# A decoder layer on one core: routing inside the attention's batches, and expert rows that are normed and scattered straight to the output

**Profiler page.** One profiled execution on the slowest core, in us unless ns is written; L12 is line 12 of the kernel. 1 busy time (PEld: TensorE's weight loads), 2 busy tenths in 40 slices (PEclk: granted clock), 3 DMA queues, 4 the chain that ended last, 5 costly groups with the idle time before them and its releaser, 6 DMA issues.

```text
span 2919.1 us, 70614 instructions
## 1 busy us (share of the span) xinstructions
PE 2709.9 (93%) x28248; PEld 2289.5 (78%) x28248; DVE 1979.4 (68%) x3986; ACT 1718.3 (59%) x3422; POOL 2124.4 (73%) x1708
## 2 busy tenths in 40 slices
PE   5699999999999999999999999999999999997281
PEld 3588888888888888888888888888888888886250
DVE  6667777777777777777777777767777777774104
ACT  2367666666667666667666666667666667663020
POOL 2287787787787787787787778787778787776405
PEclk9699999999999999999999999999999999998595
DMA  3100000000000000000000000000000000000032
GB/s 98 47 9 18 9 20 7 20 9 7 20 9 18 9 20 7 20 9 19 9 20 8 8 20 7 20 9 18 9 20 7 20 9 8 8 9 19 25 94 65
DMA packets 89904, 57.73 MB, mean 20 GB/s; under 512 B 14806, under 2 KB 87211, under 8 KB 89586
## 3 DMA queue, kind: packets, MB, share of 16 engines
q1 hardware_dynamic: 87538, 49.42, 5.9%
q0 software_dynamic: 2048, 3.91, 0.5%
HBM read 44.93 MB, written 8.65 MB: 18 GB/s over the span
## 4 chain that ended last, share of the span: by engine, by line
PE 90%; issue 4%; POOL 3%; DVE 1%; ACT 1%; DMA 0%; POOLq 0%; DVEq 0%; SPq 0%; ACTq 0%
PE ps L1335 26%; PE ps L1366 24%; PE ps L1325 8%; PE ps L1316 4%; PE ps L1317 3%; PE ps L1318 3%; PE ps L1300 3%; PE ps L1301 3%; PE ps L1302 3%; PE ps L1375 3%; PE ps L1384 2%; PE ps L1307 2%; PE ps L1473 1%; PE ps L1480 1%; POOL prob_T L665 1%
## 5 line engine op out<-in xcount | busy, mean ns | idle before, releaser
L620 POOL TENSOR_TENSOR key_sums<-key_sums,prob_T 128x512 f32<-128x512 f32 (+1 forms) x1408 | 1811.1, 1286 | 162.1 <-ACT prob_T L783 1.3
L1013 DVE TENSOR_REDUCE mx<-ps 128x1 f32<-128x400 f32 (+1 forms) x2048 | 1061.4, 570 | 437.5 <-PE ps L1325 379.9
L783 ACT ACTIVATE prob_T<-ps 128x512 f32<-128x512 f32 x1536 | 833.5, 596 | 107.6 <-PE ps L1335 60.0
L1335 PE MATMUL ps<-shift,shift_w 64*128 64x256 f32 (+1 forms) x3328 | 775.1, 281 | 6.6 <-ACT shift L762 6.6
L1335 PE MATMUL ps<-q_hi,k_hi 64*128 64x256 f32 (+1 forms) x3328 | 769.0, 285 | 0.0
L1335 PE MATMUL ps<-q_lo,k_hi 64*128 64x256 f32 (+1 forms) x3328 | 746.1, 278 | 0.0
L1335 PE MATMUL ps<-q_hi,k_lo 64*128 64x256 f32 (+1 forms) x3328 | 745.7, 277 | 0.0
L1366 PE MATMUL ps<-prob_T,v_sb 128*64 128x256 f32 (+1 forms) x6656 | 740.5, 379 | 1.1 <-ACT prob_T L783 1.1
L1366 PEld LDWEIGHTS ps<-prob_T,v_sb 128*64 128x64 f32 (+1 forms) x6656 | 478.0, 137 | 242.1 <-ACT prob_T L783 2.0
L1335 PEld LDWEIGHTS ps<-shift,shift_w 64*128 64x128 f32 (+1 forms) x3328 | 573.2, 180 | 56.0 <-issue 56.0
L1335 PEld LDWEIGHTS ps<-q_lo,k_hi 64*128 64x128 f32 (+1 forms) x3328 | 555.9, 182 | 0.0
(11 more groups left out here) (172 smaller groups left out, 3355.1 us busy)
## 6 DMA issues: line engine op xcount, KB each, us to landing
shift_f<-row_shifts SPq DMA_DIRECT2D x256, 64.0 KB, 2.6
ctx_raw<-in_ctx_dram SPq DMA_DIRECT2D x16, 768.0 KB
row_shifts<-nm_T SPq DMA_DIRECT2D x512, 0.5 KB
tables<-in_L_ffn_W_dram SPq DMA_DIRECT2D x16, 256.0 KB, 3.2
slots_in<-zeros SPq DMA_DIRECT2D x32, 64.0 KB
xs<-in_x_dram SPq DMA_DIRECT2D x8, 256.0 KB, 3.0
xres<-in_x_dram SPq DMA_DIRECT2D x8, 256.0 KB, 3.0
v_sb<-slots_in SPq DMA_DIRECT2D x8, 256.0 KB, 2.7
```

The lines of the kernel that those rows point to most:

```text
L620: op = nc.gpsimd.tensor_tensor(acc[0:rows, :, :], acc[0:rows, :, :], prob_T[0:rows, :, k, :], ALU.add)
L783: nc.scalar.activation(prob_T[:, h, 2 * i - 2:2 * i, :].rearrange("p k t -> p (k t)"), ps[:, bank, :], ACT.Exp).then_inc(ring_act, 1)
L1013: v.tensor_reduce(mx[:, qt, h, c:c + 1], ps[:, at.bank("mx", r, c, qt, h), 0:WID[c]], AX.X, ALU.max).then_inc(ring_dve, 1)
L1335: return mm(ps[0:rows, bank, n * T:n * T + T], keys_part, query_part[lanes, :], start=(step == 0), stop=(step == 3))
```

**Old kernel.**

- time, median of 3 runs: 2920.29 us (2919.21 to 2920.5)
- time of the profiled execution: 2920.9 us
- span in that profile: 2919.1 us
- TensorE (PE) busy: 2709.9 us, 93%
- VectorE (DVE) busy: 1979.4 us, 68%
- ScalarE (ACT) busy: 1718.3 us, 59%
- GpSimd (POOL) busy: 2124.4 us, 73%
- share of TensorE in the chain of work that ended last: 90%

**Task.**

```python
def _L0_ffn_ref(x, Wr, W1, W2):
    cap = max(math.ceil(t * CAPACITY_FACTOR / E), 1)   # t = 4096, E = 8: 512
    xf = x.reshape(t, d)
    probs = jax.nn.softmax(xf.astype(jnp.float32) @ Wr, axis=-1)
    eidx = jnp.argmax(probs, axis=-1)
    p_tok = jnp.take_along_axis(probs, eidx[:, None], axis=1)[:, 0]
    onehot = jax.nn.one_hot(eidx, E, dtype=jnp.int32)
    rank_all = jnp.cumsum(onehot, axis=0) - onehot
    rank = jnp.take_along_axis(rank_all, eidx[:, None], axis=1)[:, 0]
    keep = rank < cap
    ...
    xe = xf[dispatch]
    h = jnp.maximum(jnp.einsum('ecd,edf->ecf', xe, W1), 0.0)
    ye = jnp.einsum('ecf,efd->ecd', h, W2)
    ye = ye * (pe * valid.astype(ye.dtype))[:, :, None]
    y = jnp.zeros((t, d), dtype=x.dtype).at[dispatch.reshape(-1)].add(ye.reshape(E * cap, d).astype(x.dtype))
    return y.reshape(b, s, d)
x = _layernorm(x + attn(x))                # 16 x 256 tokens of 128; gated recurrence
x = _layernorm(x + xattn(x, ctx_1024))     # 16 heads of 64, 1601 keys a batch
x = _layernorm(x + _L0_ffn_ref(x, ...))    # 8 experts, 128 -> 512 -> 128
```

**Patch.** Routing is done batch by batch, in the batch after the one that it routes: slot 3 transposes the rows, slot 4 computes logits and the choice, slot 6 the ranks, to which running counts per expert (`filled`) are added, and slot 7 has two indirect writes to the slots. Three PSUM fills per batch join the ring. A slot row now has 130 elements: the token's 128, the probability of its expert, and its number. Slots without a token hold the number 4096, which the last scatter leaves out by its bounds. Every batch's rows are also normed without an expert's output and stored to the output (slots 3 and 5). The experts read their slots, add output times probability to the row, norm it and scatter it to its token's place in the output, over what was stored there. The weights of all eight experts have their own places and are loaded near the end of attention. The 33 zeroing transfers ahead of the token loads become one, after the second context load.

```diff
+ROUTE_PAIRS = {1: ("dve", "out"), 3: ("act", "x2t"), 4: ("dve", "logits"), 6: ("dve", "ranks")}
...
+        if s in ROUTE_PAIRS and kind != "first":
+            put(*ROUTE_PAIRS[s], -1)
...
+        at_weights = [decays[:, e * EW:(e + 1) * EW] for e in range(2)]
+        at_weights += [region[:, (e - 2) * EW:(e - 1) * EW] for e in range(2, E)]
...
-            sp.wait_ge(consts_ready, 1)
-            for s in range(SLOTS // P):
-                sp.dma_start(xe_dram[s * P:(s + 1) * P, :], zeros[:, :]).then_inc(slots_zeroed, 16)
-            sp.dma_start(ye_dram[SLOTS:SLOTS + 1, :], zeros[0:1, :]).then_inc(slots_zeroed, 16)
...
+            def store_dropped(b):
+
+                sp.wait_ge(o_rows, b + 1)
+                sp.dma_start(out[b].rearrange("(t p) d -> p t d", p=P), out_rows).then_inc(o_out, 16)
...
+            sp.wait_ge(consts_ready, 2)
+            sp.dma_start(xe_dram.rearrange("(s p) d -> p s d", p=P),
+                         no_row[:, None, :].broadcast_to([P, SLOTS // P, RW])).then_inc(slots_zeroed, 16)
...
+            load_weights(0)
+            load_weights(1)
+
+            sp.wait_ge(key_sum, at.n(12, NJ - 1, 12))
+            sp.wait_ge(ring_full, at.full("pv", NJ - 1))
+            for e in range(2, E):
+                load_weights(e)
             sp.wait_ge(c_scatter, 16 * NT)
...
+            for e in range(E):
+                sp.dma_start(xe[:, e, :, :], xe_dram[e * CAP:(e + 1) * CAP].rearrange("(t p) d -> p t d", p=P))\
+                    .then_inc(xe_in[e], 16)
+            store_dropped(B - 1)
...
+            def finish_norm(b):
...
+                nc.gpsimd.tensor_copy(x2_rows[:, :, D + 1:RW].rearrange("p t a -> p (t a)").bitcast(I32),
+                                      token_ids[:, b * QT:(b + 1) * QT]).then_inc(x2_rows_ok, 1)
+
+            def dropped_rows(b):
+
+                power(rstd2[:, :], ve2[:, :], o_var, b + 1, o_pow)
...
+                for qt in range(QT):
+                    last = nc.gpsimd.tensor_scalar(out_rows[:, qt, :], x2_rows[:, qt, 0:D], mv2[:, qt, 0:1],
+                                                   rstd2[:, qt:qt + 1], ALU.subtract, ALU.mult)
+                last.then_inc(o_rows, 1)
+
+            def to_slots(b):
...
+                pool.wait_ge(x2_rows_ok, b + 1)
+                pool.wait_ge(c_dest, b + 1)
+                for qt in range(QT):
+                    t = b * QT + qt
+                    nc.gpsimd.indirect_dma_start(
+                        xe_dram[:, :], bass.IndirectOffsetOnAxis(ap=dest[:, t:t + 1], axis=0), x2_rows[:, qt, :], None,
+                        bounds_check=SLOTS - 1, oob_is_err=False).then_inc(c_scatter, 16)
...
+                    if at.kind != "first":
+                        if s == 1:
+                            finish_norm(at.b - 1)
+                        if s == 3:
+                            dropped_rows(at.b - 1)
+                        if s == 7:
+                            to_slots(at.b - 1)
...
-            pool.wait_ge(f_out, 16 * E + HELD)
...
+            finish_norm(B - 1)
+            to_slots(B - 1)
+            dropped_rows(B - 1)
+
...
+            pool.wait_ge(o_out, 16 * B)
+            power(rstd[:, :], ve[:, :], g_var, 1, g_pow)
+            for e in range(E):
+                pool.wait_ge(g_ready, e + 1)
+                for t in range(ST):
                     nc.gpsimd.indirect_dma_start(
-                        y_all[:, t, :], None, ye_dram[:, :], bass.IndirectOffsetOnAxis(ap=dest[:, t:t + 1], axis=0),
-                        bounds_check=SLOTS, oob_is_err=False).then_inc(c_gather[g % 2], 16)
-                if g >= 1:
-                    power(rstd[:, :], ve[:, :], g_var, g, g_pow)
...
+            def choose(at, b):
+
+                dve.wait_ge(ring_full, at.full("logits", -1))
+                logits = ps[:, at.bank("logits", -1), 0:QT * E].rearrange("p (t e) -> p t e", e=E)
+                route(v.tensor_reduce(top[:, :], logits, AX.X, ALU.max))
+
+                wait(dve, c_exp, b)
+                route(v.tensor_tensor(lm[:, :, :], logits, over(top), ALU.subtract))
+                v.tensor_scalar(rk[:, :, :], lm[:, :, :], 0.0, None, ALU.is_ge).then_inc(ring_dve, 1)
+                _, count = at.freed("logits", -1)
+                dve.wait_ge(ring_dve, count)
+                v.scalar_tensor_tensor(cand[:, :, :], rk[:, :, :], -float(E), iota8[:, :, :], ALU.mult, ALU.add)\
+                    .then_inc(c_lm, 1)
+                dve.wait_ge(c_lm, b + 1)
...
+            def place(at, b):
+
+                dve.wait_ge(c_exp, b + 1)
...
+                dve.wait_ge(x2_rows_ok, b + 1)
+                route(v.reciprocal(x2_rows[:, :, D:D + 1].rearrange("p t a -> p (t a)"), tden[:, :]))
+                dve.wait_ge(ring_full, at.full("ranks", -1))
+                counts = ps[:, at.bank("ranks", -1), 0:(QT + 1) * E].rearrange("p (t e) -> p t e", e=E)
+                route(v.tensor_tensor(rk[:, :, :], counts[:, 0:QT, :],
+                                      filled[:, None, :].broadcast_to([P, QT, E]), ALU.add))
+                v.tensor_tensor(filled[:, :], filled[:, :], counts[:, QT, :], ALU.add).then_inc(ring_dve, 1)
+                _, count = at.freed("ranks", -1)
+                dve.wait_ge(ring_dve, count)
+                dve.wait_ge(c_hot, b + 1)
+                route(v.tensor_tensor(cand[:, :, :], rk[:, :, :], hot[:, :, :], ALU.mult))
+                route(v.tensor_reduce(rank[:, :], cand[:, :, :], AX.X, ALU.add))
...
 
             def batch(at):
...
+            for e in range(E):
+                h = h_rows[e % 2]
+                dve.wait_ge(f_y, e + 1)
+                for t in range(ST):
+                    last = v.scalar_tensor_tensor(h[:, t, :], ps[:, 6 + e % 2, t * P:t * P + P], xe[:, e, t, D:D + 1],
+                                                  xe[:, e, t, 0:D], ALU.mult, ALU.add)
+                last.then_inc(f_sum, 1)
+                dve.wait_ge(f_sum, e + 1)
...
+                v.tensor_scalar(ve[:, :], mv[:, :, 1], 1e-5, None, ALU.add).then_inc(g_var, 1)
+                dve.wait_ge(g_pow, e + 1)
+                if e >= 2:
+
+                    dve.wait_ge(g_out[e % 2], 16 * ST * (e // 2))
+                for t in range(ST):
+                    last = v.tensor_scalar(y_rows[:, e % 2, t, :], h[:, t, :], mv[:, t, 0:1], rstd[:, t:t + 1],
+                                           ALU.subtract, ALU.mult)
+                last.then_inc(g_ready, 1)
+                dve.wait_ge(g_ready, e + 1)
 
...
+            def turn_x2(at, b):
+                pe.wait_ge(x2_rows_ok, b + 1)
+                bank = bank_of(at, "x2t", -1)
+                for qt in range(QT):
...
+            def route_logits(at):
+                bank, = banks_of(at, ("logits", -1), also=[("x2t", -1)])
+                for qt in range(QT):
+                    last = mm(ps[:, bank, qt * E:qt * E + E], x2T[:, qt * P:qt * P + P], fwr_sb[:, :],
+                              start=True, stop=True)
+                last.then_inc(ring_full, 1)
...
+                pe.wait_ge(c_hot, b + 1)
+                bank = bank_of(at, "ranks", -1)
+                o = lambda t: ps[:, bank, t * E:t * E + E]
+                for t in range(QT + 1):
+                    for before in range(t):
+                        last = mm(o(t), ones[:, :], hot[:, before, :], start=(before == 0), stop=(t == QT and before == QT - 1))
+                    if t < QT:
+                        last = mm(o(t), tri[:, :], hot[:, t, :], start=(t == 0), stop=True)
                 last.then_inc(ring_full, 1)
 
...
+            def up(e):
+                pe.wait_ge(f_xT, e + 1)
+                pe.wait_ge(w_in[e], 32)
+                for f in range(FC):
+                    if e > 0:
+                        pe.wait_ge(f_relu, (e - 1) * FC + f + 1)
+                    mm(ps[:, 2 + f, 0:CAP], w1_sb[e][:, f * P:f * P + P], xeT[:, e % 2, :], start=True, stop=True)\
+                        .then_inc(f_h, 1)
...
+            for e in range(E):
+                up(e)
+                if e < E - 1:
+                    turn_slots(e + 1)
+                down(e)
```

More of the change, by code:

```diff
@@ L319, in decoder_layer @@
         heads_raw = sb("heads_raw", [P, T])
-        x2_rows = sb("x2_rows", [P, QT, P])
+        x2_rows = sb("x2_rows", [P, QT, RW])
+        stats2 = sb("stats2", [P, QT, 6])
+        mv2 = sb("mv2", [P, QT, 2])
+        ve2 = sb("ve2", [P, QT])
+        rstd2 = sb("rstd2", [P, QT])
+        lm, ex, cand, hot, rk = (sb(name, [P, QT, E]) for name in ("lm", "ex", "cand", "hot", "rk"))
+        filled = sb("filled", [P, E])
+        top, vmin, tden, rank, keep, slot = (sb(name, [P, QT]) for name in
+                                             ("top", "vmin", "tden", "rank", "keep", "slot"))
+        dest = sb("dest", [P, NT], I32)
         heads_T = sb("heads_T", [P, NJ, T])
@@ L336, in decoder_layer @@
[L336 to L345, removed]
@@ L358, in decoder_layer @@
```

(138 more changed lines are left out.)

265 lines of the change are left out of this document (82 added, 183 removed).

**After the run.** Run time went down by 3.7%.

The changed kernel takes 2811.15 us (median of 4 runs, 2807.67 to 2811.87) against 2919.76 us for the kernel before (now the median of 4 runs): ratio 0.9626, 95% interval [0.9614, 0.9638], or 108.6 us less. The forecast was 2836 us, with 2815 to 2862 us as its range. The profiled execution of the changed kernel (2807.67 us) was the fastest of its four, the other three took 2811.0 to 2811.9 us. So differences read from the two traces come to 113.2 us, 4.6 us more than the medians say.

A forecast was written before the change was run, and what follows sets the result against it. The prediction took attention to be bound by TensorE, and the tail by latency and GpSimd with TensorE mostly idle. Savings of 127 us less 43 us added gave 2836 us, range 2815 to 2862 us.

The forecast's parts named there:

- 127 us saved: Whole kernel: sum of the savings forecast for the tail's routing and scatters, the ending, the experts and the start.
- 43 us added: Attention: 30 us of new TensorE products, 10 us of stalls, and 3 us for the single zeroing transfer.
- a transfer that was charged and cost nothing: Single zeroing transfer: may hold up the first row shifts by 3 us.
- Routing and writes out of the tail: Tail ahead of experts: routing (40 us) and 32 scatters (41 us) shrink to 15 and 3 us, saving 63 us.
- The ending: Last 69 us: about 5 us stay in the expert stage, about 14 us remain at the end; 50 us saved.
- The experts: Expert stage: the eight experts stay paced by TensorE; resident weights save perhaps 3 us.
- The start: Zeroing transfers delay token loads by 15.1 us, but VectorE is in set-up until 25.6 us; 11 us gained.
- The attention: Attention's added cost: TensorE's new products, 30 us over 15 batches, plus 10 us of stalls.
- The stalls: Attention: serial choice and placement delay the row maxima, 0.5 to 1 us a batch, 10 us in all.
- counts whole: Attention: TensorE has no free time, so its new products and transposes add their full time, about 2 us a batch.
- The strongest way to end slower: Attention: serial chains delay freeing the ring's banks, stalling TensorE 9 us a batch, 135 us, giving 2961 us; slower has chance 0.04.

**Why the kernel got faster, and why the forecast missed.**

**The main cause.** The kernel got 108.6 us faster because work in the tail now runs under attention and under the experts. The kernel before ended with 229.1 us behind its last attention batch in which work for all 32 token tiles ran in one line and TensorE did little but the experts: routing, 32 indirect writes at 1.28 us each on GpSimd, the experts, then stores, 32 indirect reads, norms and output. The change leaves 103.4 us of it. Measured one part at a time: with the 32 writes moved back behind the last batch the stretch ahead of the experts grew by 38.9 us (2846.9 us in all against 2811.2 us); with the store, gather and norm put back at the end the last stretch grew by 48.0 us (2857.2 us); with the transposes of the next expert put back behind the down product the experts took 9.7 us more (2819.0 us). The rest of the 67 us saved ahead of the experts is the routing of the other 15 batches: from the last attention result to the first of those writes it is 41.2 us before and 12.5 us after. No kernel took that part back alone. Attention pays for all of it with only 18.3 us.

**What the forecast missed.** It was 2836 us, with 127 us saved and 43 us added, a net of 84 us; the medians differ by 108.6 us and the two profiled runs by 113.2 us. Of those 29 us by the traces, 22 come from attention, 7.5 from the experts, 4 from routing and writes, and 3 from a transfer that was charged and cost nothing; the start and the ending gave 7 us less than forecast.

**Routing and writes out of the tail: right, a little small.** The forecast took 63 us off for the routing operations and indirect writes that leave the tail: 25 us for the operations and 38 for the writes. It was 67 us, and the traces show 28.7 us and 38.3 us. So the estimate for the operations was off: 12.5 us of them are left, not 15, and there had been 41.2.

**The ending: right.** The forecast took 50 us off because each expert's rows are normed and scattered straight to the output under the next expert; the traces show 48.2 us, and putting the old ending back costs 48.0 us of that stretch. The four indirect writes of an expert, about 5.0 us of GpSimd, fit under TensorE's 8.0 us of the next one. The Trainium skill, page "DMA: Bandwidth & Descriptors", section "Anatomy of one DMA — SWDGE (gpsimd) path", puts the fixed part of such a transfer at about 2 us, mostly the confirmation of the last write. The trace agrees with the size: the writes to the output landed 2.3 us after their issue (median of 32). Only behind the last expert is that landing not covered by TensorE's next expert.

**The experts: wrong size and wrong part.** The forecast gave 3 us to weights that are all resident. The gain was 10.5 us, and 9.7 of them come from an edit that the forecast passed over: the transposes of the next expert stand between this one's up and down products, so TensorE no longer waits 0.68 us for the transposed copy and waits 0.34 us in place of 0.78 us for the relu. Put back behind the down product, they bring the pace from 8.02 to 9.40 us an expert, that of the kernel before (9.33 to 9.42 us), although the weights stay resident. So resident weights give nothing that the pace shows.

**The start: right direction, twice too large.** The forecast gained 11 us by taking the zeroing transfers from ahead of the token loads. It knew that VectorE is in its set-up until 25.6 us, and its own figures don't give 11: TensorE's first token transposes started at 31.5 us before, waiting for the tokens, and start at 25.66 us after, waiting for VectorE's last set-up instruction. That is 5.8 us. The 3 us allowed for the single late zeroing transfer did not show: it was issued at 113.4 us and landed 16.1 us later, before the first row shifts were sent at 130.4 us, and these follow the last context load by 17.3 us, as against 17.2 us in the kernel before.

**The attention: the failed step.** The forecast charged 40 us: 30 us of TensorE's new products (15 batches at 2 us) and 10 us of stalls (0.5 to 1 us a batch). It was 18.3 us, and these 22 us make most of the miss. The stalls are absent: VectorE's placement (2.2 us) falls into a wait of 2.98 us for the next slot's first products and ends 0.38 us before they come, and only the three slots with new products grow. And the products cost less than the forecast's "counts whole". They take 1.86 us a batch from start to start, not 2. They fill waits of 0.1 us that were there ahead of the denominators in each of the three slots, under a busy column that reads 163 of 163 us: in the slot with the rank products the denominators started 0.53 us behind the query products, and the first rank product now starts 0.43 us behind them. A steady gain of 0.02 to 0.05 us in the slots makes the net 1.32 us a batch; what brings it is open, and it is there also in the first batch, which routes nothing. Fourteen batches at 1.32 us make 18.5 us, and the routing in the last batch adds next to nothing.

**The strongest way to end slower was real, only further off.** The forecast feared that VectorE's serial chains would hold back the ring's banks, at 9 us a batch. With 3 us more of such work a batch they did hold them back: TensorE waited for a bank and each batch took 1.9 us more (2838.3 us, 27.2 us in all). From this one point the change as it stands is, by estimate, within about 1.2 us of that edge. Nothing here came near 9 us a batch.

**What to carry to other kernels.**

Work that runs in one line behind a stage bound by TensorE can go under that stage, engine by engine: here what GpSimd and VectorE do there was free up to the wait into which it falls, and only TensorE's part was paid. So look for the place, not the busy share: a chain of 2.2 us was free where VectorE waited 3.0 us, and 3 us more cost 1.9 us although VectorE was busy for only three quarters of an attention batch. In a diff that is mostly about data movement, read the order of TensorE's own instructions too: here moving the four transposes of each expert was worth 9.7 us.

**What the runs showed of the hardware.**

- TensorE's clock fell in the middle of a stage that has no gap in TensorE's busy time. With five rank products a batch (8 columns each) the granted clock was 1.00, 2.4 GHz, from 160 to 2670 us; with ten of them it was 0.50, 1.2 GHz, for 3.4 us behind them in 8 of 14 batches, at 1.69 us each time. Whether their narrowness or their number does it is not shown.
- A stretch in which TensorE is shown busy all the time can still hold short waits: 1.86 us of new products made a batch 1.32 us longer, and 0.1 us in each of three slots was a wait ahead of the denominators.
- An indirect write of 128 rows holds GpSimd for 0.97 us, and 32 in a row start 1.28 us apart; spread over attention the same writes, with everything else kept, cost nothing that the batches show (2374.0 us with them, 2373.7 us without).
